# An adaLN block on one core: reciprocal square roots by a power on GpSimd and one Newton step on VectorE

### What is the reference?

```python
def reference(x, ..., c, wmod):
    mod = (silu(c) @ wmod).reshape(2, 6, 1, 512)
    sa, ca, ga, sb, cb, gb = (mod[:, n] for n in range(6))
    ga = (2 * (ga >= 0) - 1) * maximum(abs(ga), 0.25)       # gb likewise
    h = layernorm(x) * (1 + ca) + sa                        # the first norm, eps 1e-5
    x = x + ga * rglru_forward(h, ...)                      # W_in, gates, a complex scan over time, W_out
    h = layernorm(x) * (1 + cb) + sb                        # the second norm
    gate, up = split(h @ ternary(w_gate_up).T)              # 2 x 2048 columns
    u = silu(gate) * up
    un = u * rsqrt(mean(u * u) + eps)                       # the RMS norm
    return x + gb * (un @ ternary(w_proj).T)
```

### Which lines change?

The helper `rsqrt` (an integer guess and three Newton steps, twelve operations on VectorE) goes. In its place GpSimd raises the 128x4 tile to the power of -0.5 (`root`), with a tile of constants mhalf as exponent, and VectorE makes one Newton step (`polish`, four operations). Three semaphores carry the power to VectorE. The polish stands later in VectorE's program than the root did: for ln1 at slot 11 behind hb of that slot, for the RMS at slot 1 behind hb, for ln2 at slot 14 ahead of its apply. The variance of ln2 (`norm_rstd`) moves ahead of hb in slot 13. On GpSimd the powers stand at slots 0, 10 and 13, ahead of what else it does there.

```diff
@@ constants and semaphores
-RSQRT_MAGIC = 0x5F3759DF
...
+        mhalf = sb("mhalf", [P, NT], f32)
...
-            "proj_done", "ssq_done", "rms", "y_free", "out_ready", "x1_kept")}
+            "proj_done", "ssq_done", "rms", "y_free", "out_ready", "x1_kept",
+            "ln1_root", "ln2_root", "rms_root")}
...
-        LN, RMS = 23, 13
+        LN, RMS = NT + 11, 5
...
@@ -757,30 +758,24 @@
         def _(dve):
             V = nc.vector
 
-            def rsqrt(name, n, w):
-
+            def polish(name, n, w, step):
 
                 v, y, t = w[:, 0, :], w[:, 1, :], w[:, 2, :]
-                V.tensor_scalar(y.bitcast(i32), v.bitcast(i32), 1, None, ALU.logical_shift_right)\
-                 .then_inc(sg[name], 1)
-                dve.wait_ge(sg[name], n + 1)
-                V.tensor_scalar(y.bitcast(i32), y.bitcast(i32), -1.0, float(RSQRT_MAGIC), ALU.mult, ALU.add)\
-                 .then_inc(sg[name], 1)
+                dve.wait_ge(sg[name + "_root"], step + 1)
+                V.tensor_tensor(t, y, y, ALU.mult).then_inc(sg[name], 1)
                 V.tensor_scalar(v, v, -0.5, None, ALU.mult).then_inc(sg[name], 1)
-                for r in range(3):
-                    dve.wait_ge(sg[name], n + 3 * r + 3)
-                    V.tensor_tensor(t, y, y, ALU.mult).then_inc(sg[name], 1)
-                    dve.wait_ge(sg[name], n + 3 * r + 4)
-                    V.tensor_tensor(t, t, v, ALU.mult).then_inc(sg[name], 1)
-                    dve.wait_ge(sg[name], n + 3 * r + 5)
-                    V.scalar_tensor_tensor(y, t, 1.5, y, ALU.add, ALU.mult).then_inc(sg[name], 1)
-                dve.wait_ge(sg[name], n + 12)
+                dve.wait_ge(sg[name], n + 2)
+                V.tensor_tensor(t, t, v, ALU.mult).then_inc(sg[name], 1)
+                dve.wait_ge(sg[name], n + 3)
+                V.scalar_tensor_tensor(y, t, 1.5, y, ALU.add, ALU.mult).then_inc(sg[name], 1)
+                dve.wait_ge(sg[name], n + 4)
 
 
             V.memset(ph[:, :, :], 0.0).then_inc(sg["zeroed"], 1)
             V.memset(carry[:, :, :], 0.0).then_inc(sg["carried"], 1)
             V.memset(ones[:, :], 1.0).then_inc(sg["zeroed"], 1)
             V.memset(on1[:, :], 1.0).then_inc(sg["zeroed"], 1)
+            V.memset(mhalf[:, :], -0.5).then_inc(sg["zeroed"], 1)
             V.memset(mone[:, :], -1.0).then_inc(sg["zeroed"], 1)
             dve.wait_ge(sg["sil_made"], 1)
             for k in range(KD):
@@ -922,10 +917,9 @@
                     V.tensor_scalar(dev, dev, 1.0 / D, 1e-5, ALU.mult, ALU.add).then_inc(sg[name], 1)
                     dve.wait_ge(sg[name], base + n + 6)
                     V.scalar_tensor_tensor(var, diff, 0.25, dev, ALU.mult, ALU.add).then_inc(sg[name], 1)
-                    n += 7
-                    dve.wait_ge(sg[name], base + n)
-                    assert n + 12 == LN
-                    rsqrt(name, base + n, nw[:, which])
+
+                def norm_polish(which, step, name):
+                    polish(name, LN * step + NT + 7, nw[:, which], step)
 
                 def norm_apply(which, src, ready):
                     for j in range(NT):
@@ -1086,12 +1080,12 @@
 
                 def rms_factor():
                     dve.wait_ge(sg["ssq_done"], c)
-                    base = RMS * (c - 1)
                     V.tensor_scalar(nw[:, 2, 0, :], PX[0][:, 0:NT], 1.0 / H, float(np.finfo(np.float32).eps),
                                     ALU.mult, ALU.add).then_inc(sg["rms"], 1)
-                    dve.wait_ge(sg["rms"], base + 1)
-                    assert 13 == RMS
-                    rsqrt("rms", base + 1, nw[:, 2])
+                    assert RMS == 5
+
+                def rms_polish():
+                    polish("rms", RMS * (c - 1) + 1, nw[:, 2], c - 1)
 
                 def finish(j):
                     dve.wait_ge(sg["proj_done"], HM * c)
@@ -1117,6 +1111,7 @@
                         split1(1)
                     if a2 and hm == 13:
                         norm_stats(1, x1n, a, "ln2")
+                        norm_rstd(1, a, "ln2")
                     if a1 and hm == 13:
                         splitx(0)
                         splitx(1)
@@ -1126,6 +1121,7 @@
                             dve.wait_ge(sg["t1_done"], KD * (b + 1))
                         else:
                             dve.wait_ge(sg["t2_done"], KD * a)
+                        norm_polish(1, a, "ln2")
                         norm_apply(1, x1n, "z2_ready")
                     if f:
                         hidden(hm)
@@ -1168,12 +1164,12 @@
                     if a1 and hm == 10:
                         norm_rstd(0, b, "ln1")
                     if a1 and hm == 11:
+                        norm_polish(0, b, "ln1")
                         norm_apply(0, z, "z1_ready")
-                    if a2 and hm == 13:
-                        norm_rstd(1, a, "ln2")
                     if prev and hm == 0:
                         rms_factor()
                     if prev and hm == 1:
+                        rms_polish()
                         for j in range(NT):
                             finish(j)
                     if a2 and hm == 15:
@@ -1209,7 +1205,7 @@
                  .then_inc(sg["signed_made"], 1)
 
             def iteration(i, f, a2, a1, prev):
-                c, a = i, i + 1
+                c, a, b = i, i + 1, i + 2
 
                 def add_squares(hm):
                     pool.wait_ge(sg["hid_sq"], HM * c + hm + 1)
@@ -1250,6 +1246,13 @@
                     pool.wait_ge(sg["y_ready"], NT * a + j + 1)
                     G.tensor_tensor(x1n[:, j, :], x1n[:, j, :], yb[:, j % 2, :], ALU.add).then_inc(sg["x1_ready"], 1)
 
+                def root(name, which, step, n):
+                    if i_is(i, -2):
+                        pool.wait_ge(sg["zeroed"], 5)
+                    pool.wait_ge(sg[name], n)
+                    G.tensor_tensor(nw[:, which, 1, :], nw[:, which, 0, :], mhalf[:, :], ALU.pow)\
+                     .then_inc(sg[name + "_root"], 1)
+
                 def finish(j):
                     pool.wait_ge(sg["y_free"], NT * (c - 1) + j + 1)
                     if j == 0:
@@ -1260,9 +1263,15 @@
                     h = prep_of(i, hm, SCALE)
                     if h is not None:
                         prep(h)
+                    if prev and hm == 0:
+                        root("rms", 2, c - 1, RMS * (c - 1) + 1)
                     if prev and hm == 1:
                         for j in range(NT):
                             finish(j)
+                    if a1 and hm == 10:
+                        root("ln1", 0, b, LN * b + NT + 7)
+                    if a2 and hm == 13:
+                        root("ln2", 1, a, LN * a + NT + 7)
                     if a2:
                         if hm == 5:
                             rotate_in(0)
```

### What does the profiler show before the change?

One profiled execution on the slowest core, in us unless ns is written; L12 is line 12 of the kernel. 1 busy time (PEld: TensorE's weight loads), 2 busy tenths in 40 slices (PEclk: granted clock), 3 DMA queues, 4 the chain that ended last, 5 costly groups with the idle time before them and its releaser, 6 DMA issues.

```text
span 2223.9 us, 27933 instructions
## 1 busy us (share of the span) xinstructions
PE 1958.7 (88%) x9058; PEld 1073.8 (48%) x9058; DVE 1779.8 (80%) x2751; ACT 1141.6 (51%) x1818; POOL 855.3 (38%) x472
## 2 busy tenths in 40 slices
PE   6551799999899989999998989999998999999998
PEld 4431345545454545545454545445454545445454
DVE  6869796987979696987879696987879696988842
ACT  5574645546363645546363645546363645446342
POOL 3334242443525252433425162534425162534432
PEclk9565899999999999999999999999999999999999
DMA  6321000101000010101010010001010010000000
GB/s 219 120 62 38 19 19 1 39 20 38 19 34 23 19 38 0 38 19 38 19 38 19 19 38 9 29 19 38 19 38 19 19 38 19 19 19 20 20 20 19
DMA packets 47208, 71.94 MB, mean 32 GB/s; under 512 B 6209, under 2 KB 14401, under 8 KB 47170
## 3 DMA queue, kind: packets, MB, share of 16 engines
q1 hardware_dynamic: 47170, 71.46, 9.3%
HBM read 54.67 MB, written 16.78 MB: 32 GB/s over the span
## 4 chain that ended last, share of the span: by engine, by line
PE 39%; DVE 34%; issue 13%; ACT 11%; POOL 1%; DVEq 1%; SPq 0%; ACTq 0%; DMA 0%; POOLq 0%
PE PU L443 8%; PE PG L443 8%; PE Y L453 8%; PE PX L385 7%; PE PX L308 6%; DVE hb L1079 4%; DVE hr L1084 3%; DVE rfg L1029 3%; ACT ev L574 3%; DVE ra L1017 2%; DVE ph L965 2%; DVE xs L1054 2%; ACT hid L688 2%; DVE ph L977 2%; DVE h L947 1%
## 5 line engine op out<-in xcount | busy, mean ns | idle before, releaser
L1218 POOL TENSOR_TENSOR hid<-hid 128x512 f32<-128x512 f32 x240 | 410.2, 1709 | 884.4 <-ACT hid L701 884.4
L443 PE MATMUL PU<-h,wgu 128*128 128x512 f16 x2048 | 498.0, 387 | 99.8 <-DVE hb L1079 99.8
L453 PE MATMUL Y<-wpr,hr 128*128 128x512 f32 x2048 | 568.1, 420 | 0.0
L443 PE MATMUL PG<-h,wgu 128*128 128x512 f16 x2048 | 491.1, 381 | 4.9 <-DVE h L947 2.5
L695 ACT ACTIVATE hr<-hb 128x512 fp32r<-128x512 f32 x256 | 160.9, 628 | 624.3 <-DVE hb L1079 624.0
L453 PEld LDWEIGHTS Y<-wpr,hr 128*128 128x128 f32 x2048 | 387.5, 190 | 104.6 <-issue 2.7
L443 PEld LDWEIGHTS PU<-h,wgu 128*128 128x128 bf16 x2048 | 195.3, 99 | 366.5 <-DVE hb L1079 145.8
L443 PEld LDWEIGHTS PG<-h,wgu 128*128 128x128 bf16 x2048 | 179.3, 98 | 261.6 <-issue 53.5
L1079 DVE SCALAR_TENSOR_TENSOR hb<-PU,hid 128x512 f32<-128x512 f32 x256 | 175.0, 684 | 157.9 <-PE PU L443 149.7
L1084 DVE TENSOR_TENSOR hr<-hb,hr 128x512 fp32r<-128x512 f32 x256 | 219.7, 858 | 62.1 <-ACT hr L695 60.6
L688 ACT ACTIVATE hid<-PG 128x512 f32<-128x512 f32 x256 | 150.2, 587 | 215.8 <-PE PG L443 215.7
(11 more groups left out here) (162 smaller groups left out, 2708.1 us busy)
## 6 DMA issues: line engine op xcount, KB each, us to landing
z<-in_L_attn_x_dram SPq DMA_DIRECT2D x32, 512.0 KB, 4.0
x1n<-in_L_attn_x_dram SPq DMA_DIRECT2D x32, 512.0 KB, 3.9
out_dram<-x1c SPq DMA_DIRECT2D x32, 512.0 KB, 2.8
x1c<-in_L_ffn_w_gate_up_dram SPq DMA_DIRECT2D x32, 256.0 KB, 3.6
x1c<-in_L_ffn_w_proj_dram SPq DMA_DIRECT2D x16, 256.0 KB, 3.1
x1n<-in_L_wmod_dram SPq DMA_DIRECT2D x3, 1024.0 KB, 5.2
xri<-in_L_wmod_dram SPq DMA_DIRECT2D x3, 1024.0 KB, 6.2
rfg<-in_L_attn_W_in_dram SPq DMA_DIRECT2D x1, 1024.0 KB, 8.5
```

What stands on the lines that cost most here:

```text
L443: last = mm(bank[:, :], wgu[:, k, up * H + hm * P:up * H + (hm + 1) * P], h2[:, p, k, :], start=k == p == 0, stop=k == KD - 1 and p == 1)
L453: last = mm(Y[j][:, :], hr[:, hm % 4, p, j * P:(j + 1) * P], wpr[:, hm, :], start=hm == p == 0, stop=hm == HM - 1 and p == 1)
L1218: G.tensor_tensor(ssum[:, :], ssum[:, :], sq[:, :], ALU.add).then_inc(sg["sum_done"], 1)
```

### How long did it take before?

| | before |
|---|---|
| median of 3 runs | 2227.35 us |
| span of the profiled execution | 2223.9 us |
| TensorE (PE) busy | 1958.7 us, 88% |
| VectorE (DVE) busy | 1779.8 us, 80% |
| ScalarE (ACT) busy | 1141.6 us, 51% |
| GpSimd (POOL) busy | 855.3 us, 38% |
| chain that ended last: PE, DVE, issue, ACT | 39%, 34%, 13%, 11% |

### What did the forecast say?

The limit was taken to alternate: VectorE from slot 1 to 10, TensorE from slot 12. Savings of 1.6 + 0.93 = 2.5 us, times about 15, gave 38 us, less 4 us: 2193 us, range 2182 to 2222.

### Did it help?

New time over old: 0.9869, so faster.

The changed kernel takes 2198.37 us (2197.97 to 2199.65, 4 runs) against 2227.54 us for the kernel before (now 4 runs): a ratio of 0.9869, 95% interval 0.9855 to 0.9883, 29.2 us faster. Its profiled execution took 2198.32 us with a span of 2196.4 us. The spans differ by 27.5 us, so 27.5 of the 29.2 us can be followed in the traces.

The account below looks back on a forecast made before the run.

Parts of the forecast that it names:

- The RMS root, 1.6 us an iteration: Behind the RMS, where VectorE has hardly a gap: four operations instead of twelve save 1.6 us, expected to come through whole.
- That a power fits into about 1.3 us: Between variance and polish, VectorE's two 512-wide operations, about 1.3 us, hide a 128x4 power on GpSimd; its price unmeasured.
- The first norm's root, 0.93 us an iteration: Before w_out: VectorE saves as much as at the RMS, but TensorE stood still only 0.93 us, which bounds the gain.
- The sum: Whole kernel: 1.6 + 0.93 = 2.5 us in an iteration of 124.5 us, times about 15, gives 38 us before a deduction.
- 4 us off in all for such collisions: Whole kernel: 4 us deducted from the gain for GpSimd operations that now fall at other moments against VectorE's.
- The second norm's root, nothing: At the second norm TensorE is busy 33.1 of 33.3 us, so the shorter root gains nothing.
- The way to the slower side: At two roots on the path, a 5 us power makes VectorE wait 3.7 us each: about 2265 us; chance of slower 0.08.

### Why was the prediction right, and where its steps missed?

**The outcome.** The forecast was 2193 us with a range of 2182 to 2222, and the kernel takes 2198.37 us against 2227.54. The main cause is that VectorE has four small operations instead of twelve at two roots that lie on the path: the RMS root gives 1.20 us in each steady iteration and the first norm's root 0.37 us. Two runs show it. With six operations instead of twelve, at the old places and with nothing on GpSimd, the kernel took 2190.78 us against 2227.15, 36.4 us less. With all twelve operations at the changed kernel's places it took 2246.35 us against 2225.96, 20.4 us more. So neither the places nor the hand-over is needed for the gain, and the hand-over takes some of it back.

**The RMS root, 1.6 us an iteration: the place right, the size too large.** It gives 1.20 us: from the variance to the first use of the root VectorE needs 2.44 instead of 3.64 us. VectorE is the limit behind it, so these come through whole: with this root alone changed the kernel took 2211.31 us against 2225.96, and a steady iteration 123.34 instead of 124.51 us.

**That a power fits into about 1.3 us, the time of two wide operations of VectorE, and is hidden there: this step failed.** The length was guessed from a 512-wide addition (1.27 us). A 128x4 power took 1.40 us, and with the hand-over at both ends VectorE waits 0.31 us. The first polish operation began 0.39 us later behind hb than with a multiplication in the power's place, so only about 1.0 us of a power is hidden. By itself the power is hardly longer than that: it took 1.02 us where VectorE was not running an operation with two SBUF inputs, and 1.40 us beside hr, one of the very two operations that were to hide it. With the multiplication, from the variance to the first use of the root took 2.03 us, so the power costs 0.41 us there: 1.6 us is what would have come with a short operation.

**The first norm's root, 0.93 us an iteration, bounded by TensorE's wait: the mechanism half right.** Only 0.37 us came. VectorE's piece there, from the norm's first small operation to the first yb, which releases TensorE, became 0.36 us shorter (7.49 after 7.85 us), though eight operations were gone. The power, in front of GpSimd's additions of squares in slots 10 and 11, moved them, and where VectorE had lost 1.08 us beside one of them (a 0.15 us operation took 1.23), it now lost 1.06 us and 0.96 us beside two. With both additions only 4 columns wide the piece took 5.47 us, 2.02 us less, with no operation stretched. The sum had 4 us off in all for such collisions; at this root they and the wait of 0.31 us cost VectorE 1.25 us more than before in every iteration, some 16 us over 13 iterations. The bound itself was also misread: the profile gives 0.93 us of idle time before w_out, but the ends of matmuls are modelled, and what could be won was 1.10 us: from the first row of 24 matmuls with W_out to the second TensorE took 8.14 us, and three runs stopped at 7.03 to 7.05 us (with the two additions small, with one Newton step in the kernel before, and with the multiplication).

**The second norm's root, nothing: right in the steady iterations, where TensorE is the limit.** In the one iteration that has a second norm but no first one, VectorE ran through that root without a gap and TensorE waited for its result. There the changed kernel takes 12.33 instead of 13.45 us from hb of slot 13 to hb of slot 15; with the RMS root alone changed it still takes 13.44 us. By the starts of hb, the whole change gained 2.4 us over the last two iterations of the feed-forward part, the RMS root and the first norm's root alone together 1.0 us; the rest, 1.4 us, is put down to this root, which was not changed alone.

**Why the total still fell close: in good part luck.** The forecast was 15 times 2.53 us less 4 us: 34 us. Only 13 of the 15 iterations are steady ones, and they gave 13 x 1.56 = 20.3 us, 12.6 us short of the sum. By the starts of hb the changed kernel is 4.9 us ahead at slot 14 of the first iteration with a feed-forward part and gains 2.4 us in the last two. These 7.3 us stand against 5.1 us for the other two iterations of the sum, for reasons that the sum had not priced. That makes 27.6 us. How much of the 4.9 us is the change is not shown exactly: with the first norm's root alone changed it was 3.4 us there, but two traces can differ by as much as 1.6 us in this part without the change (with the RMS root alone changed, which changes nothing there, the kernel was 1.6 us ahead at slot 0 of that iteration and 0.1 us behind at slot 14). The last 1.6 us of the 29.2 are in neither trace, as the traced execution of the kernel before was that much faster than its median. So of the 12.6 us too many, 7.8 were made up for: by the 4 us taken off, by 2.2 us at the two ends and by 1.6 us of chance.

**The way to the slower side**, a power of some 5 us, was not met: it took 1.40 us.

### What carries over to other kernels?

Where an in-order engine is the limit, short dependent operations cost by their number: here 0.2 us each. Before such work is handed to an engine that stands idle, time that very operation at that very width and beside what the first engine will be doing, and look at what stands behind it in that engine's program: a delay there moves wide operations into the limiting engine's small ones. Fewer steps at the old place may be worth more than the hand-over, if the result is exact enough.

### What did the runs show of the hardware that had not been expected?

- On GpSimd the time of a 128x4 operation hangs on the operation and on what VectorE does beside it. The power took 1.01 or 1.02 us in 5 of 48 cases and 1.40 to 1.42 us in the 43 that began beside a VectorE operation with two SBUF inputs (hr or xs). The multiplication took 0.20 us in the same five places and 0.57 to 0.61 us in the others. The additions made 4 columns wide took 0.20 to 0.25 us in 30 of 32 cases.
- VectorE and GpSimd hold each other up, and which of them pays depends on the moment. A GpSimd addition of 1.26 us that starts between VectorE's small operations holds the next one with two SBUF inputs until its own end (1.22 to 1.25 instead of about 0.16 us). Where the same addition began in the last 0.5 us of the apply (a row of four wide operations), with hr right behind, it took 2.21 to 2.23 us, and VectorE lost nothing. The Trainium skill, GPSIMD Engine Reference, section Key points, says that GpSimd shares its SBUF interfaces with VectorE and contends with instructions that have two SBUF inputs or run in a 2-port mode; the traces agree for y times y and for hr, which have two. In the changed kernel the apply too was held, for 0.96 us, by an addition that began 0.28 us after it, so what decides between the two outcomes stays open.
- TensorE's granted clock was 0.76 in a w_out pair that followed 1.90 us of standing still, in five iterations, and 1.00 in others with the same wait. That cost 1.7 us each time. What parts the five from the others no run here shows.
